# VectorE's order around the end of a layer: two groups of the interleaved recurrence and two of its gate moved behind other work, the last output projection in another PSUM bank

**Profile.** One profiled execution on the slowest core, in us unless ns is written; L12 is line 12 of the kernel. 1 busy time (PEld: TensorE's weight loads), 2 busy tenths in 40 slices (PEclk: granted clock), 3 DMA queues, 4 the chain that ended last, 5 costly groups with the idle time before them and its releaser, 6 DMA issues.

```text
span 3127.2 us, 44946 instructions
## 1 busy us (share of the span) xinstructions
PE 2449.9 (78%) x16656; PEld 1461.4 (47%) x16656; DVE 1975.8 (63%) x3475; ACT 1760.5 (56%) x2969; POOL 862.6 (28%) x452
## 2 busy tenths in 40 slices
PE   4588787886878868887788777887788887878877
PEld 2255354553545535455354443544445444454544
DVE  5546676576755767467674676736767377772755
ACT  4446556465555645566455665646655475553644
POOL 0114151141502315033150322404233041420532
PEclk9799898998989989998899988999888998889989
DMA  2001000110001001000010100001010010100110
GB/s 71 0 25 29 14 21 13 35 26 18 19 11 39 23 18 30 18 22 23 21 26 18 25 23 21 23 18 25 22 25 20 18 28 19 25 19 21 33 28 16
DMA packets 49467, 72.69 MB, mean 23 GB/s; under 512 B 6480, under 2 KB 23248, under 8 KB 48976
## 3 DMA queue, kind: packets, MB, share of 16 engines
q1 hardware_dynamic: 49232, 69.57, 8.7%
HBM read 33.90 MB, written 4.19 MB: 12 GB/s over the span
## 4 chain that ended last, share of the span: by engine, by line
PE 45%; DVE 20%; issue 17%; ACT 12%; POOL 4%; SPq 0%; DVEq 0%; DMA 0%; ACTq 0%; POOLq 0%
PE ps L547 6%; PE ps L399 5%; PE ps L668 4%; PE ps L559 3%; PE ps L630 3%; PE ps L675 3%; ACT big L783 3%; PE ps L642 3%; PE ps L620 2%; PE ps L585 2%; PE ps L586 2%; ACT L783 2%; POOL work L1545 2%; DVE den L1405 2%; PE ps L503 2%
## 5 line engine op out<-in xcount | busy, mean ns | idle before, releaser
L783 ACT ACTIVATE big<-ps 128x512 f32<-128x512 f32 x896 | 495.2, 596 | 491.5 <-PE ps L585 163.0
L1549 POOL TENSOR_TENSOR work<-work,big 128x1024 f32<-128x1024 f32 x128 | 303.8, 2374 | 1436.2 <-DVE big L1385 1426.6
L1545 POOL TENSOR_TENSOR work<-work,rden 128x1024 f32<-128x1024 f32 x128 | 245.7, 1920 | 665.2 <-DVE rden L1407 665.2
L1390 DVE TENSOR_REDUCE ssq<-big 128x16 f32<-128x1024 f32 x128 | 155.1, 1212 | 159.2 <-ACT big L783 158.8
L1553 POOL TENSOR_TENSOR work<-work,rn 128x1024 f32<-128x1024 f32 x128 | 249.4, 1948 | 10.0
L642 PE MATMUL ps<-ff,layer_w 128*128 128x128 f32 x1024 | 167.5, 315 | 78.4 <-DVE y L1412 62.3
L668 PE MATMUL ps<-work,mlp_w 128*128 128x512 f32 (+1 forms) x384 | 205.3, 669 | 25.3 <-ACT work L783 24.6
L642 PEld LDWEIGHTS ps<-ff,layer_w 128*128 128x128 f32 x1024 | 153.9, 224 | 119.3 <-issue 110.6
L1405 DVE TENSOR_REDUCE den<-work 128x8 f32<-128x1024 f32 x128 | 155.8, 1217 | 83.2 <-ACT work L783 82.9
L783 ACT ACT_TABLE_LOAD x158 | 202.7, 1283 | 2.8
L630 PEld LDWEIGHTS ps<-big,v_shift 128*64 128x64 f32 x2048 | 143.1, 147 | 110.4 <-issue 109.5
(11 more groups left out here) (214 smaller groups left out, 5352.1 us busy)
## 6 DMA issues: line engine op xcount, KB each, us to landing
v_shift<-v_win SPq DMA_DIRECT2D x240, 128.0 KB, 2.3
layer_w<-in_layers SPq DMA_DIRECT2D x64, 256.0 KB, 3.3
mlp_w<-in_mlps SPq DMA_DIRECT2D x16, 533.0 KB, 3.7
x_in<-in_x SPq DMA_DIRECT2D x8, 512.0 KB, 4.7
out<-work SPq DMA_DIRECT2D x8, 512.0 KB, 3.7
big<-in_table SPq DMA_DIRECT2D x1, 2048.0 KB, 9.9
front_w<-in_front SPq DMA_DIRECT2D x1, 1408.0 KB, 5.6
work<-in_mask SPq DMA_DIRECT2D x1, 256.0 KB, 4.0
```

What stands on the lines that cost most here:

```text
L783: return nc.scalar.activation(out, in_, func, **more)
L1545: add(p, p, each(rden[:, i % 2, :], P), ALU.mult).then_inc(p_norm.sem, 1)
L1549: add(rot[:, i % 2, :], rot[:, i % 2, :], rot_sin, ALU.add).then_inc(rot_sum.sem, 1)
```

**Old kernel.**

| what | value |
|---|---|
| profiled execution, its own time | 3128.99 us |
| its span | 3127.2 us |
| PE busy | 2449.9 us (78%) |
| DVE busy | 1975.8 us (63%) |
| ACT busy | 1760.5 us (56%) |
| POOL busy | 862.6 us (28%) |
| ACT table loads | 158, 202.7 us, 1283 ns each |
| chain that ended last | PE 45%, DVE 20%, issue 17%, ACT 12%, POOL 4% |
| residual additions `y<-y,ps` | 128, 36.3 us busy; 228.3 us idle before them, released by PE |

**Computes.**

```python
def step(carry, kv):                       # the recurrence, over time
    p = jnp.maximum(bb, u + kk)
    out = (e1 * aa + e2 * vv) / (e1 + e2)
    ...
x = x + r * wkv                            # the gate
for _ in range(NUM_CYCLES):                # the gating network
    tf = _coupling_net(out, ...)
    out = out + coupling * _twist(out)

def _layer(x, wqkv, qs, ksc, wo, lg, lb, w1, b1, w2, b2):
    ...
    o = local_attention(q, k, v)
    x = x + o @ wo                         # output projection, residual
    h = shift_token(x)
    h = (h - mu) / jnp.sqrt(var + 1e-05) * lg + lb
    h = h @ w1 + b1
    a, g = jnp.split(h, 2, axis=-1)
    x = x + (a * jax.nn.gelu(g, approximate=False)) @ w2 + b2
```

**Patch.** The second `values` group and the two gate groups move to later places on VectorE (values 47, 48 to 48, 49; gates 49, 50 to 51, 52). The third cycle, `SECOND` and `OUT0` move by two places on all engines. The last output projection of each layer writes bank 3 of PSUM instead of bank 4 and so no longer waits for the addition before it.

```diff
-        CYCLE_AT, SECOND, OUT0 = (17, 27, WKV0 + 14), WKV0 + 24, WKV0 + 47
+        CYCLE_AT, SECOND, OUT0 = (17, 27, WKV0 + 16), WKV0 + 26, WKV0 + 49
...
                     pe.wait_ge(s_sub.sem, s_sub.at(li, min(i + 3, NT)))
-                    if i:
+                    if 0 < i < NT - 1:
                         pe.wait_ge(y_tile.sem, y_tile.at(li, i))
                     for hp in range(PAIRS):
-                        last = mm(ps[:, 4, 0:P], wo[:, hp, :], o_ring[:, i % 2, hp, :], start=(hp == 0), stop=(hp == PAIRS - 1))
+                        last = mm(ps[:, 3 if i == NT - 1 else 4, 0:P], wo[:, hp, :], o_ring[:, i % 2, hp, :], start=(hp == 0), stop=(hp == PAIRS - 1))
...
                 for c in range(2):
-                    yield from place.until(WKV0 + 10 + c)
+                    yield from place.until(WKV0 + 11 + c)
                     step = wkv[c]
                     dve.wait_ge(wkv_exp2.sem, wkv_exp2.at(b, 2 * c + 2))
...
                 for c in range(2):
-                    yield from place.until(WKV0 + 12 + c)
+                    yield from place.until(WKV0 + 14 + c)
                     step = wkv[c]
                     dve.wait_ge(step.sem, step.at(b, 11))
...
                     dve.wait_ge(wo_ps.sem, wo_ps.at(li, i + 1))
                     tile = y[:, i * P:(i + 1) * P]
-                    tt(tile, tile, ps[:, 4, 0:P], ALU.add).then_inc(y_tile.sem, 1)
+                    tt(tile, tile, ps[:, 3 if i == NT - 1 else 4, 0:P], ALU.add).then_inc(y_tile.sem, 1)
```

**Forecast.** Layer 0's tail was taken as bound by one chain through DVE. Net -4.2 us a batch over seven batches gave -29 us, the bank in nine other tails -4: 3128.9 - 33 = 3096 us, range 3072 to 3123.

**After the run.** Change in run time: -1.6%.

The changed kernel took 3076.87 us (median of four runs, 3076.38 to 3077.20) against 3127.88 us for the kernel before on the same chip (3126.59 to 3129.80). The ratio is 0.9836, with a 95% interval of 0.9819 to 0.9853: 51 us less.

The account below looks back on a forecast made before the run.

Parts of the forecast that it names:

- Layer 0's norm: Layer 0's tail: second half's norm comes 5 us earlier, with a recurrence group behind the additions and gate groups moved later.
- two steps of the third cycle: Layer 0's tail: they leave PE's tail, about 1.5 us, and come back in layer 1's first slot.
- Layer 1: Tail gains 1 us; two more table loads a batch, perhaps half exposed, cost 1.3; work in first slot costs 0.5.
- The table loads: ACT: the front part's two sigmoid steps fall into two slots, adding two loads of 1.28 us a batch, perhaps half exposed.
- The step that failed: Last output projection: its own bank saves about 0.5 us in each of nine other tails, -4 us.
- The last batch: Final batch, with nothing interleaved: forecast 1 us shorter, at the bank's about 0.5 us a tail.
- The way to the other side: Layer 1's displaced work costs more than layer 0's tail gains: 1.5 us a batch net, 3139 us; chance of slower 0.08.

**Why the prediction was right in direction and too small in size.**

The prediction gave 3096 us with a range of 3072 to 3123, and a chance of 0.85 to faster; 3076.87 us lies inside, but the gain is 51 us where 33 were forecast.

The main cause of the measured outcome is that at the end of a layer PE no longer waits for DVE to come to the residual additions. Before, DVE did the next batch's recurrence (layer 0) and angles (layer 1) first, and PE idled 3.13 us before its last output projection in layer 0 and 5.63 us in layer 1. In layer 0 the second norm also stood behind the gates of the recurrence. Two parts of the change end PE's wait independently, so their gains do not add. With the bank alone the kernel took 3077.60 us, with everything but the bank 3080.23 us, with both 3076.87 us, from 3128 us. A regular batch went from 382.3 to 375.5 us in all three; only two batches of the kernel with the old bank took 0.8 and 2.6 us longer. Seven of the eight batches gain so.

The equal length is made up differently. The bank alone took 1.3 us out of layer 0 and 5.6 out of layer 1, the new places alone 6.0 and 0.8, both together 6.3 and 0.5. With the bank changed, the later places cost layer 1 5.0 us (160.9 to 165.9), and DVE's new order earns 3.4 us in layer 0 (212.9 to 209.5).

- Layer 0's norm was forecast 5 us earlier, as the additions stood behind a recurrence group and the norm behind another and two gate groups. It came 5.9 us earlier: 3.1 up to the last addition and 2.8 from there to the turn back. Right, with 0.9 us more than forecast. The gates' share is shown by two runs: with only the third cycle and what follows it two places later (the shift) the kernel took 3125.41 us, with the gates behind the norm as well 3098.64 us.
- That two steps of the third cycle leave PE's list in layer 0's tail was put at about 1.5 us, and not entered in the sum. From the turn back to the end layer 0 took 18.1 us instead of 18.3. The down projection right behind PE's wait took 4.78 us instead of 2.81, and the granted clock of this stretch was 0.86 instead of 0.92, so the slower matmuls took what the shorter list gave.
- Layer 1 was forecast to gain 1 us in its tail, to lose 1.3 us to two more table loads and 0.5 us in its first slot. The tail gained 1.1 us, the slots lost 1.1 us where 1.8 were forecast, and the lead-in was 0.5 us shorter, so that the layer gained 0.5 us where a loss of 0.8 was forecast. The net of the tail is right by luck as much as by reading: it is 7.0 us gained up to the last addition less 5.9 lost behind it, and neither size was given. Two of the four angle reductions moved behind the additions and the sines came between the gelus, both as forecast. But with three reductions behind the additions the norm came 2.0 us later after them, and PE's wait for the MLP's last products grew from 1.55 to 3.78 us, as a sine with its two table loads stood ahead of the gelus.
- The table loads rose by 14, as forecast. A load took 1283 ns on the page of the profile. The Trainium skill, "ScalarE: Activation LUTs", section "What ACT_TABLE_LOAD costs", has the same figure for every set: the trace agrees. The section adds about 1380 ns of drain to a switch of set; here the next activation started 1.29 us after the load did (2699.44 and 2700.73 us), so the trace shows no such time.
- The step that failed is the bank's: its own share was put at about 0.5 us in each of nine tails, all but layer 0's seven with work of the next batch beside them. By itself the bank is worth 50.8 us, since without it PE idled 5.63 us before layer 1's last projection, and the two last additions started 2.1 and 2.5 us apart in layers 0 and 1. The prediction read the wait of 3.13 us in layer 0, gave its removal to the reordering, and gave layer 1's wait of 5.63 us, which stands in PE's row, no term. As a term on top of the reordering its 4 us was right, 3.4 measured; as an account of what the change owes to its parts it was not.
- The last batch, with nothing interleaved, was forecast 1 us shorter and was 4.5 us shorter. The additions came only 0.7 us sooner in each of its two layers; 1.5 us came behind layer 0's turn back, where the granted clock rose from 0.82 to 0.91, and 1.3 us in the slots of layer 1, where it rose from 0.94 to 0.96. Not all of it is the bank's: with the shift alone, which changes no instruction of this batch, it took 281.7 us instead of 283.8, at a granted clock of 0.89 instead of 0.82 behind layer 0's turn back.
- The way to the other side, layer 1 losing more than layer 0 gains, is real and smaller than layer 0's gain: with the bank and the shift and no new order on DVE the kernel took 3102.33 us, 24.7 us more than with the bank alone. So on top of the bank, the new order on DVE (25.5 us) just pays for the shift that it needs.

Summed, the forecast was 4.7 us a batch, with the bank's 0.5 in layer 1, and 6.8 were measured. The difference is 0.9 from the norm, 0.8 from layer 1's balance (0.5 gained for 0.3 lost) and 0.4 from layer 0's slots and its end; the last batch brought another 3.5 us that were not forecast. How much of the 6.8 is the waits and how much the clock stays open: adding one copy of 1.1 us to the chain of each batch lengthened the kernel by 24 us, as the matmuls behind it fell to half the clock, and more came elsewhere. In the eight kernels traced here the regular batch took only three lengths: 382.3 us (before; the shift alone), 378.9 (shift and gates; bank and shift; whole change with one more copy) and 375.5 (bank; all but the bank, with two exceptions; all). That such different kernels fall on the same lengths is a measurement; that the batch's loop settles on lengths that suit the clock's ups and downs fits it and is not shown.

In the kernel with one more copy, PE's wait grew from 1.50 to 2.50 us, and the four matmuls behind it took 1.6 us longer. The Trainium skill, "TensorE: Matmul & The Clock Gate", section "HAM oscillation — how this bites in real kernels", tells of short bursts of matmuls between waits that each start at the lower clock. By that rule a wait costs more than its own length; the trace agrees, though the waits that the page tells of are about 3 to 5 us, longer than this one.

**What to carry to other kernels.**

When a PSUM bank is shared by a producer and a consumer on a busy engine, look at the idle time before the producer in every stage, not in one: a spare bank took three edited lines and brought as much as a reordering over four engines. The gains of two changes that end the same wait do not add, so each should be timed alone before both are kept: here the bank alone, 3077.60 us, is as fast as the whole. A shift that gives places to one engine moves the work of all: count the table loads that it splits and look at what they now stand ahead of. And do not take each microsecond at face value. One more microsecond ahead of matmuls cost 3.4 us a batch here, and a batch in which nothing was changed got 2.1 us shorter.

**What the runs showed of the hardware.**

- One more ScalarE copy of 1.1 us a batch cost 3.4 us a batch: the four matmuls behind the wait took 3.72 instead of 2.12 us (sums of the timeline's rows), at a granted clock of 0.77 instead of 1.00.
- The granted clock followed a fixed pattern in each regular batch of the kernel before, of the bank alone and of the whole change. Its mean over a batch was 0.897, 0.900 and 0.905. Taken as a mix of its two levels, 1.2 and 2.4 GHz, that is 78.5, 75.1 and 71.7 us at the lower one. The bank alone and the whole change had equal batches of 375.5 us all the same, so the time at the lower level is no measure of the whole.
- Eight kernels had regular batches of only three lengths, 3.4 us apart, but for two batches of one of them.
- The last batch has the same instructions in the kernel before and with the shift alone, and took 283.8 and 281.7 us. The granted clock was 0.82 and 0.89 behind the turn back of its layer 0, and 0.94 and 0.96 in its slots.
